# The same instructions in other orders on all engines, and a written-out list for the last chunks

### What is the reference?

```python
def reference(x, ...):
    x = x + conv_attention(ln_over_channels(x), ...)   # x: (32, 64, 56, 56)
    t = to_tokens(x)                                   # (32, 3136, 64)
    t = t + moe(ln(t), router_w, w1, b1, w2, b2)
    return from_tokens(t, x)

def conv_attention(x, ...):        # 16x16 queries, 237 pooled keys per image, 8 heads
    q = avg_pool(x, 16); q = q + dwconv3x3(q); q = layernorm(q) @ qw.T
    p = cat([avg_pool(x, n) + dwconv3x3(avg_pool(x, n)) for n in (11, 8, 6, 4)])
    k, v = split(layernorm(p) @ kvw.T)
    o = softmax(q @ k.T * SCALE) @ v @ projw.T + projb
    return bilinear_resize(o, 56, 56)

def moe(tokens, router_w, w1, b1, w2, b2):             # 8 experts, the best 2 per token
    combine = normalised_top2(softmax(tokens @ router_w.T))
    out = tokens
    for e in range(8):
        out = out + combine[:, e:e+1] * (gelu(tokens @ w1[e] + b1[e]) @ w2[e] + b2[e])
    return out
```

### Which lines change?

No instruction is added or removed. The steps of every engine's prologue stand in other orders, and the prologue reaches further on some engines and less far on others. The body of each engine is ordered anew, and is now repeated for offsets 2 to 8 alone; what is left for the last chunks stands in lists of their own. Of the body, the scalar engine now has the first gelu of the next chunk before the two `tokens` copies instead of behind them, the tensor engine has two `second` steps ahead of `resize` and of the last `first`, and SP has `out` three chunks behind the `store` before it instead of two. In the last list the routing (`top`) of chunk 13 and its `rows` stand ahead of more of the work of chunks 11 and 12.

```diff
+LAST = 8
 ...
 ORDER_PE = [ ... in another order ... ]      # also ORDER_ACT, ORDER_DVE, ORDER_POOL, ORDER_SP
 BODY_PE = [
-    ("second", 1, 3), ("centre2", 4), ("first", 2, 2), ("first", 2, 3), ("first", 2, 4), ("rows", 3), ("open", 2),
-    ("first", 2, 5), ("first", 2, 6), ("resize", 5), ("first", 2, 7), ("second", 2, 0), ("second", 2, 1),
-    ("first", 3, 0), ("first", 3, 1), ("back", 4), ("second", 2, 2),
+    ("first", 2, 2), ("first", 2, 3), ("first", 2, 4), ("rows", 3), ("first", 2, 5), ("open", 2), ("first", 2, 6),
+    ("second", 2, 0), ("second", 2, 1), ("resize", 5), ("first", 2, 7), ("first", 3, 0), ("first", 3, 1), ("back", 4),
+    ("second", 2, 2), ("second", 2, 3), ("centre2", 5),
 ]
 BODY_ACT = [
-    ("square2", 3), ("gelu", 1, 2), ("gelu", 1, 3), ("shares", 2), ("gelu", 1, 4), ("gelu", 1, 5), ("high", 3),
-    ("gelu", 1, 6), ("gelu", 1, 7), ("tokens", 3, 0), ("tokens", 3, 1), ("tanh", 3), ("pair", 3), ("gelu", 2, 0),
-    ("gelu", 2, 1),
+    ("shares", 3), ("gelu", 2, 4), ("gelu", 2, 5), ("gelu", 2, 6), ("high", 4), ("gelu", 2, 7), ("gelu", 3, 0),
+    ("tokens", 4, 0), ("tokens", 4, 1), ("tanh", 4), ("pair", 4), ("gelu", 3, 1), ("square2", 5), ("gelu", 3, 2),
+    ("gelu", 3, 3),
 ]
 BODY_DVE = [
-    ("split_attention", 5), ("y", 1), ("weigh", 2, 0), ("weigh", 2, 1), ("ssq2", 4), ("weigh", 2, 2), ("top", 4, 0),
-    ("weigh", 2, 3), ("top", 4, 1), ("scale_tokens", 4, 0), ("scale_tokens", 4, 1), ("weigh", 2, 4), ("top", 4, 2),
-    ("weigh", 2, 5), ("weigh", 2, 6), ("top", 4, 3), ("top", 4, 4), ("top", 4, 5), ("weigh", 2, 7), ("attention", 5),
+    ("weigh", 1, 6), ("top", 3, 4), ("top", 3, 5), ("weigh", 1, 7), ("attention", 4), ("split_attention", 5), ("y", 1),
+    ("weigh", 2, 0), ("weigh", 2, 1), ("ssq2", 4), ("weigh", 2, 2), ("top", 4, 0), ("weigh", 2, 3), ("top", 4, 1),
+    ("scale_tokens", 4, 0), ("scale_tokens", 4, 1), ("weigh", 2, 4), ("top", 4, 2), ("weigh", 2, 5), ("top", 4, 3),
 ]
 BODY_POOL = [
-    ("gap", 2), ("expert_shares", 2), ("scale", 3), ("low", 3),
+    ("scale", 4), ("low", 4), ("gap", 4), ("expert_shares", 4),
 ]
 BODY_SP = [
-    ("spread", 4, 2), ("spread", 4, 3), ("store", 5), ("out", 3), ("spread", 5, 0), ("spread", 5, 1),
+    ("spread", 3, 0), ("spread", 3, 1), ("spread", 3, 3), ("spread", 3, 2), ("store", 4), ("out", 1),
 ]
+TAIL_PE = [
+    ("first", 11, 2), ("first", 11, 3), ("open", 11), ("rows", 12), ("first", 11, 4), ("second", 11, 0),
+    ("first", 11, 5), ("first", 11, 6), ("first", 11, 7), ("second", 11, 1), ("first", 12, 0), ("second", 11, 2),
+    ("rows", 13), ("first", 12, 1), ("second", 11, 3), ("first", 12, 2), ("back", 13), ("first", 12, 3), ("open", 12),
 ...
+]
+TAIL_DVE = [
+    ("top", 12, 4), ("weigh", 10, 6), ("top", 12, 5), ("weigh", 10, 7), ("attention", 13), ("y", 10), ("weigh", 11, 0),
+    ("weigh", 11, 1), ("ssq2", 13), ("top", 13, 0), ("top", 13, 1), ("top", 13, 2), ("weigh", 11, 2), ("top", 13, 3),
+    ("top", 13, 4), ("top", 13, 5), ("weigh", 11, 3), ("weigh", 11, 4), ("scale_tokens", 13, 0), ("weigh", 11, 5),
 ...
+]
+TAIL_SP = [
+    ("out", 10), ("spread", 12, 0), ("spread", 12, 1), ("spread", 12, 2), ("store", 13), ("spread", 12, 3),
+    ("spread", 13, 0), ("spread", 13, 1), ("spread", 13, 2), ("spread", 13, 3), ("out", 12), ("out", 11), ("out", 13),
+]
 ...
         def repeated(steps):
-            return [(s[0], c + s[1], *s[2:]) for c in range(ENTRY, ALL + 3) for s in steps if c + s[1] < ALL]
+            return [(s[0], c + s[1], *s[2:]) for c in range(ENTRY, LAST + 1) for s in steps]
 ...
-            stage1_pe(ORDER_PE + repeated(BODY_PE))
+            stage1_pe(ORDER_PE + repeated(BODY_PE) + TAIL_PE)
```

More of the change, by code:

```diff
@@ L157 @@
[L157 to L166, removed]
@@ L167 @@
-    ("open", 3), ("second", 3, 0), ("second", 3, 1), ("first", 3, 6), ("first", 3, 7), ("resize", 6), ("first", 4, 0),
-    ("first", 4, 1), ("back", 5), ("second", 3, 2),
+    ("center", 0, 0), ("center", 0, 1), ("center", 0, 2), ("center", 0, 3), ("center", 0, 4), ("normalize", 0, 0),
+    ("normalize", 0, 1), ("center", 0, 5), ("center", 0, 6), ("normalize", 0, 2), ("normalize", 0, 3),
+    ("center", 1, 0), ("normalize", 0, 4), ("normalize", 0, 5), ("normalize", 0, 6), ("center", 1, 1),
+    ("center", 1, 2), ("center", 1, 3), ("normalize", 1, 0), ("center", 1, 4), ("center", 1, 5), ("center", 1, 6),
@@ new lines @@
+    ("pv", 1, 0, 0), ("exp", 1, 1, 3), ("exp", 1, 1, 4), ("resize", 1), ("exp", 1, 1, 5), ("back", 0), ("pv", 1, 0, 1),
+    ("centre2", 1), ("exp", 1, 1, 6), ("rows", 0), ("exp", 1, 1, 7), ("open", 0), ("pv", 1, 1, 0), ("pv", 1, 1, 1),
+    ("resize", 2), ("first", 0, 0), ("first", 0, 1), ("back", 1), ("first", 0, 2), ("centre2", 2), ("first", 0, 3),
+    ("rows", 1), ("second", 0, 0), ("first", 0, 4), ("resize", 3), ("first", 0, 5), ("second", 0, 1), ("first", 0, 6),
+    ("second", 0, 2), ("first", 0, 7), ("back", 2), ("first", 1, 0), ("first", 1, 1), ("centre2", 3), ("second", 0, 3),
@@ new lines @@
+    ("first", 1, 2), ("first", 1, 3), ("rows", 2), ("first", 1, 4), ("open", 1), ("first", 1, 5), ("second", 1, 0),
+    ("first", 1, 6), ("second", 1, 1), ("first", 1, 7), ("first", 2, 0), ("oproj", 1), ("back", 3), ("resize", 4),
+    ("first", 2, 1), ("first", 2, 2), ("centre2", 4), ("first", 2, 3), ("rows", 3), ("first", 2, 4), ("second", 1, 2),
+    ("second", 1, 3), ("first", 2, 5), ("first", 2, 6), ("open", 2), ("resize", 5), ("second", 2, 0), ("first", 2, 7),
+    ("first", 3, 0), ("back", 4), ("second", 2, 1), ("first", 3, 1), ("centre2", 5), ("first", 3, 2), ("first", 3, 3),
@@ L169 @@
+    ("second", 2, 2), ("second", 2, 3), ("rows", 4), ("first", 3, 4), ("first", 3, 5), ("first", 3, 6), ("open", 3),
+    ("second", 3, 0), ("second", 3, 1), ("resize", 6), ("first", 3, 7), ("first", 4, 0), ("first", 4, 1), ("back", 5),
+    ("second", 3, 2), ("second", 3, 3), ("centre2", 6),
 ]
 ORDER_ACT = [
-    ("sq", 0, 0), ("stat", 0, 0), ("sq", 0, 1), ("sq", 0, 2), ("stat", 0, 1), ("stat", 0, 2), ("sq", 0, 3),
-    ("sq", 0, 4), ("sq", 0, 5), ("stat", 0, 3), ("sq", 0, 6), ("stat", 0, 4), ("stat", 0, 5), ("sq", 1, 0),
@@ L184 @@
[L184 to L193, removed]
@@ L194 @@
-    ("tokens", 3, 0), ("tokens", 3, 1), ("gelu", 2, 1), ("tanh", 3), ("pair", 3), ("gelu", 2, 2), ("gelu", 2, 3),
-    ("square2", 4), ("shares", 3), ("gelu", 2, 4), ("gelu", 2, 5), ("gelu", 2, 6), ("high", 4), ("gelu", 2, 7),
-    ("gelu", 3, 0), ("tokens", 4, 0), ("tokens", 4, 1), ("tanh", 4), ("pair", 4), ("gelu", 3, 1),
+    ("prob", 0, 1, 3), ("split", 1), ("prob", 0, 1, 4), ("val", 1), ("prob", 0, 1, 5), ("prob", 0, 1, 6), ("qk", 1, 0),
+    ("prob", 0, 1, 7), ("osum", 0, 1), ("recip", 0, 0), ("qk", 1, 1), ("recip", 0, 1), ("prob", 1, 0, 0),
@@ new lines @@
+    ("prob", 1, 0, 1), ("prob", 1, 0, 2), ("prob", 1, 0, 3), ("prob", 1, 0, 4), ("prob", 1, 0, 5), ("square2", 0),
+    ("prob", 1, 0, 6), ("prob", 1, 0, 7), ("prob", 1, 1, 0), ("prob", 1, 1, 1), ("prob", 1, 1, 2), ("high", 0),
+    ("prob", 1, 1, 3), ("prob", 1, 1, 4), ("share_exp", 0), ("tokens", 0, 0), ("tokens", 0, 1), ("prob", 1, 1, 5),
+    ("osum", 1, 0), ("square2", 1), ("prob", 1, 1, 6), ("shares", 0), ("prob", 1, 1, 7), ("gelu_table", 0, 0),
+    ("high", 1), ("osum", 1, 1), ("gelu", 0, 0), ("tanh", 1), ("pair", 1), ("tokens", 1, 0), ("tokens", 1, 1),
@@ new lines @@
+    ("gelu", 0, 1), ("gelu", 0, 2), ("square2", 2), ("shares", 1), ("gelu", 0, 3), ("gelu", 0, 4), ("gelu", 0, 5),
+    ("high", 2), ("gelu", 0, 6), ("gelu", 0, 7), ("tokens", 2, 0), ("tokens", 2, 1), ("tanh", 2), ("pair", 2),
+    ("gelu", 1, 0), ("square2", 3), ("gelu", 1, 1), ("gelu", 1, 2), ("shares", 2), ("gelu", 1, 3), ("gelu", 1, 4),
+    ("gelu", 1, 5), ("high", 3), ("tanh", 3), ("gelu", 1, 6), ("pair", 3), ("tokens", 3, 0), ("tokens", 3, 1),
+    ("gelu", 1, 7), ("gelu", 2, 0), ("gelu", 2, 1), ("square2", 4), ("gelu", 2, 2), ("shares", 3), ("gelu", 2, 3),
@@ L197 @@
+    ("gelu", 2, 4), ("gelu", 2, 5), ("high", 4), ("gelu", 2, 6), ("gelu", 2, 7), ("gelu", 3, 0), ("tokens", 4, 0),
+    ("tokens", 4, 1), ("tanh", 4), ("pair", 4), ("gelu", 3, 1), ("square2", 5), ("gelu", 3, 2), ("gelu", 3, 3),
+    ("shares", 4), ("gelu", 3, 4), ("gelu", 3, 5), ("high", 5), ("gelu", 3, 6), ("gelu", 3, 7), ("tokens", 5, 0),
+    ("tanh", 5), ("pair", 5), ("tokens", 5, 1), ("gelu", 4, 0), ("gelu", 4, 1), ("square2", 6), ("gelu", 4, 2),
+    ("gelu", 4, 3),
 ]
 ORDER_DVE = [
-    ("ssq", 0, 0), ("ssq", 0, 1), ("xn", 0, 0), ("xn", 0, 1), ("ssq", 0, 2), ("xn", 0, 2), ("ssq", 0, 3),
@@ new lines @@
+    ("qk", 1, 0), ("max", 1, 0, 0), ("max", 1, 0, 1), ("max", 1, 0, 2), ("max", 1, 0, 3), ("den", 0, 1),
+    ("max", 1, 0, 4), ("max", 1, 0, 5), ("qk", 1, 1), ("max", 1, 0, 6), ("max", 1, 0, 7), ("router", 0, 0),
+    ("max", 1, 1, 0), ("add", 1, 0), ("max", 1, 1, 1), ("oall", 0), ("split_attention", 0), ("max", 1, 1, 2),
+    ("max", 1, 1, 3), ("attention", 0), ("max", 1, 1, 4), ("max", 1, 1, 5), ("max", 1, 1, 6), ("max", 1, 1, 7),
```

(43 more changed lines are left out.)

126 lines of the change are left out of this document (53 added, 73 removed).

### What does the profiler show before the change?

How to read it: one execution, slowest core, us unless ns; L and a number is a source line. 1 busy time by engine, 2 the same in 40 slices (tenths; PEclk the granted TensorE clock), 3 DMA queues, 4 the chain that set the end, 5 groups by cost and what they waited for, 6 DMA issues and landing times.

```text
span 277.1 us, 4765 instructions; the slowest of 8 cores (267.9 to 277.1 us)
## 1 busy us (share of the span) xinstructions
PE 236.0 (85%) x1380; PEld 164.1 (59%) x1380; DVE 194.5 (70%) x478; ACT 169.8 (61%) x388; POOL 113.9 (41%) x228
## 2 busy tenths in 40 slices
PE   3788277958978989789889999969998999999875
PEld 3677275846455865555556667555675766765541
DVE  0455792599448565369688989858889889888653
ACT  0644874365395136687835787755775877877742
POOL 6001785067103003546654365443453555555200
PEclk9999778965599555899999999999999999999999
DMA  6999300000000000054947568675685663762771
GB/s 125 278 304 324 123 1 0 2 0 1 0 2 0 2 0 1 5 154 125 232 117 265 146 163 222 153 222 162 220 197 177 231 218 120 272 239 93 276 269 64
DMA packets 16065, 38.16 MB, mean 138 GB/s; under 512 B 3028, under 2 KB 7988, under 8 KB 15800
## 3 DMA queue, kind: packets, MB, share of 16 engines
q1 hardware_dynamic: 16040, 37.86, 45.6%
HBM read 34.20 MB, written 3.65 MB: 137 GB/s over the span
## 4 chain that ended last, share of the span: by engine, by line
PE 24%; DMA 19%; DVE 16%; issue 16%; POOL 14%; ACT 7%; SPq 2%; DVEq 0%; POOLq 0%; ACTq 0%
DMA prob<-rows 10%; DMA early<-rows 5%; POOL rstd L1443 4%; DMA poolm<-in_k_pool 4%; DVE negmax L1088 3%; PE ps L703 3%; POOL uts L1450 3%; DVE early L977 3%; PE ps L601 3%; DVE prob L1426 3%; PE ps L530 3%; PE ps L537 2%; PE ps L576 2%; PE ps L1202 2%; PE ps L1255 2%
## 5 line engine op out<-in xcount | busy, mean ns | idle before, releaser
L1333 ACT ACTIVATE ps<-ps,b 128x448 f32<-128x448 f32 x112 | 63.2, 602 | 8.0 <-PE ps L1255 7.8
L1255 PE MATMUL ps<-us,w1h 128*128 128x448 f32 x112 | 44.8, 400 | 8.7 <-DVE prob L1426 7.9
L1277 PE MATMUL ps<-prob,w 128*64 128x448 f32 x224 | 48.5, 552 | 0.0
L1255 PE MATMUL ps<-us,w1l 128*128 128x448 f32 x112 | 40.9, 365 | 0.0
L1426 DVE TENSOR_TENSOR prob<-ps,prob 128x448 f32<-128x448 f32 x56 | 33.3, 618 | 10.0 <-ACT ps L1333 3.8
L1426 DVE TENSOR_TENSOR prob<-ps,early 128x448 f32<-128x448 f32 x56 | 33.1, 617 | 4.6 <-DMA early<-rows 2.7
L1255 PEld LDWEIGHTS ps<-us,w1h 128*128 128x128 f32 x112 | 21.0, 188 | 25.9 <-issue 24.3
L576 PE MATMUL ps<-center,xp 128*112 128x128 f32 x112 | 19.9, 344 | 15.1 <-DVE xn L1040 10.6
L1450 POOL TENSOR_TENSOR uts<-sq,uts 112x512 fp32r<-112x512 f32 x14 | 18.3, 1310 | 22.8 <-ACT uts L1306 22.8
L576 PEld LDWEIGHTS ps<-center,xp 128*112 128x112 f32 x112 | 17.8, 234 | 16.4 <-issue 11.7
L892 ACT ACTIVATE prob<-ps 119x512 f32<-119x512 f32 (+1 forms) x32 | 17.6, 596 | 13.0 <-PE ps L537 12.9
(11 more groups left out here) (134 smaller groups left out, 447.3 us busy)
## 6 DMA issues: line engine op xcount, KB each, us to landing
early<-rows SPq DMA_DIRECT2D x28, 448.0 KB, 6.2
prob<-rows SPq DMA_DIRECT2D x28, 448.0 KB, 6.4
xp<-in_x SPq DMA_DIRECT2D x14, 224.0 KB, 8.1
out_x<-xp SPq DMA_DIRECT2D x14, 224.0 KB, 2.2
prob<-in_k_resize SPq DMA_DIRECT2D x1, 1792.0 KB, 13.2
poolm<-in_k_pool SPq DMA_DIRECT2D x1, 1015.0 KB, 11.0
den<-parts_rows SPq DMA_DIRECT2D x4, 128.0 KB, 6.2
rows<-exact SPq DMA_DIRECT2D x28, 14.0 KB
```

The source lines that it names most:

```text
L1255: i = pe.matmul(bank(P_Z[u % 4], 128, CHUNK), w[:, 128 * e:128 * e + 128], us[:, c % RING, b, :], start=(w is w1h), stop=(w is w1l))
L1277: pe.matmul(ps[C * b:C * b + C, P_Y, 0:CHUNK], w2[:, e, :], hidc[:, u % HIDC, :], start=False, stop=(e == EPAIRS - 1), skip_group_check=Tr ...
L1333: act.activation(z, z, ACT.Gelu, bias=b1[:, u // 2:u // 2 + 1]).then_inc(hid_ready, 1)
```

### How long did it take before?

| what | value |
|---|---|
| time, median of 3 runs | 275.11 us (274.36 to 275.82) |
| profiled execution, slowest core (core 1) | span 277.1 us |
| the other cores of that execution | 267.9 to 275.8 us |
| busy: PE, DVE, ACT, POOL | 236.0, 194.5, 169.8, 113.9 us (85, 70, 61, 41%) |
| PE busy in 215 to 230 us, and in 260 to 277 us | 15.00 of 15 us, and 12.50 of 17 us |
| granted clock in 60 to 80, 80 to 100, 100 to 120 us | 0.62, 0.72, 0.68; 1.00 from 120 to 260 us |

### What was predicted before the run?

With work unchanged, only gaps could close or open, and the tensor engine set the pace in the expert stage. From 275.1 us it took 2 (body) and 1.8 (tail), prologue nothing: about 271.3 us, range 266.5 to 276 us.

### Faster or slower?

Run time went up by 3.6%.

The kernel after takes 284.88 us (283.75 to 285.88); before it took 275.47 us in the same rounds (274.36 to 277.49). The ratio is 1.036, with an interval of 1.028 to 1.043: slower by 9.4 us, where 3.8 us less was predicted. In some executions one die's cores have a lower granted clock than the others and the time is some per cent longer; the ratios leave these out, the times are medians of all.

What follows compares the result with a forecast made beforehand.

Steps and rivals of the forecast that it cites:

- The prologue: Start and attention stage, ahead of the expert stage: uncertain effect of the new order, counted as nothing, 3 us either way.
- a blocked engine: Prologue: new order blocks an in-order engine before a step others wait for, adding 5 us, ending at 277 us.
- the three waits of TensorE that the forecast read: Prologue: TensorE waits 10.6 us for normalised tiles, 4.1 for row maxima, 1.6 for exponentials; no gain counted.
- the low clock: Attention stage: clock is low there, so the forecast couldn't say another order gives a better one; nothing counted.
- The body: Expert stage: gelu ahead of tokens copies saves about half of TensorE's 3.8 us waits for the multiply, 2 us.
- The tail: Last chunks: earlier routing of chunk 13 removes the 1.46 us TensorE wait and some gaps, 1.5 to 2 us.

### Why was the prediction wrong?

Predicted were 271.3 us, with 0.67 for faster; measured were 284.88 us against 275.47, slower by 3.6% (2.8 to 4.3%), 8.9 us above the top of the range.

**The main cause is TensorE's clock in the attention stage.** The new order of the start and of the attention keeps TensorE at the lower of its two clocks (a granted clock of 0.50, which is 1.2 GHz of 2.4) for 60.5 us between 40 and 130 us, median of the cores, instead of 44.4 us. TensorE's busy time grew from 236.0 to 253.1 us on the slowest core with the same 1380 matmuls, and from 237.0 to 248.6 us in the median, nearly all of it ahead of the first gelu. The first gelu, where the expert stage begins, moved from 122.0 to 127.7 us. The rate is read without any change of order: in the kernel before, core 4 spent 20.4 us more at half clock than core 3 in the same execution and reached its first gelu 5.9 us later, 0.29 us per us. Within the kernels that were measured, each with its eight cores, one common slope gives 0.30, so 16.1 us more at half clock are an estimated 4.9 of the 5.7 us. The two cores had finished their normalised tiles at almost the same time, 50.2 and 50.9 us, so it is not a late start that makes half clock long; their first exponentials came at 63.3 and 66.8 us.

That the order brings the early fall was shown from both sides. With only the first 55 us of the old kernel in the new order, the time rose by 1.2% (0.5 to 1.9%), the clock fell at 47 to 50 us on seven of eight cores and the first gelu came at 127.0 us; on the eighth core the same order kept its clock until 58.2 us and had its first gelu at 122.6 us. The granted clocks of all its executions were as low as those of the new kernel: 0.867 to 0.879 against 0.865 to 0.872, with 0.893 to 0.905 in the old one. With the first 55 us of the new kernel put back, the ratio fell from 1.036 to 1.024, again 1.2%, and the clock fell late on seven of eight cores. The old order until 110 us brought the ratio to 1.010, the half clock to 44.4 us and the first gelu to 121.7 us.

Where the 3.6% lie, by the differences between these runs and the two kernels:

| part that was put back to the old order, in turn | ratio to before | share of that part |
|---|---|---|
| nothing (the kernel after) | 1.036 | |
| the first 55 us | 1.024 | +1.2% |
| and on to 110 us, the attention stage | 1.010 | +1.4% |
| and on to the centring of chunk 6 | 0.998 | +1.2% |
| left new: body and last chunks | | -0.2% (-0.6 to +0.3%) |

Each share has an uncertainty of half a per cent to one per cent; the first one was measured twice. The first two, 2.6% or some 7 us, go with the clock: with both put back, half clock is as before, and the estimate above gives the clock 4.9 us. The third is no clock: with half clock as before, the last add of chunk 1 still came 30.9 us after the first gelu, before 27.5 us. Which steps cost these 3 us is open. Two candidates were tried alone: the tanh of chunk 3, before which ScalarE stood 4.1 to 5.0 us on all eight cores and not at all in the old kernel, moved later (ratio 1.021, with the wait gone), and the resize and attention of chunk 2 moved earlier (1.018). Both were slower than the 1.010 that they began from, the second with the clock falling early on four of its cores, so that it is the weaker test.

All this goes by medians over the cores, while the time is that of the slowest one. In the profiled executions the slowest core before had its first gelu at 122.2 us and lost its time behind it, with 76.8 us from the last add of chunk 3 to that of chunk 10; the slowest one after had the longest half clock of all, 71.5 us, and its first gelu at 131.3 us.

Point by point:

- *The prologue was counted as nothing, 3 us either way, with a blocked engine and +5 us as the worst case.* This is the step that failed, twice over: the size was about three times that bound (3.8% by the table, some 10 us), and the mechanism was in the main another. Up to the first gelu TensorE stood less than before, not more: the three waits of TensorE that the forecast read became shorter, 10.6 to 6.9 us, 4.1 to 3.0 and 1.6 to 0.7, on the slowest core of either, and all its idle time ahead of the first gelu fell from 28.3 to 23.9 us in the median, while the stage became longer. Behind the first gelu an engine was indeed blocked, ScalarE before the tanh of chunk 3, but moving that step alone gained nothing. The forecast named the low clock (0.62, 0.72, 0.68 from 60 to 120 us) and took it as given, where it should have asked whether an order can change it, and looked at all eight cores: three of them showed, before any change, the early fall and the late gelu that the new order then gave to all.
- *The body was to give 2 us, by a gelu ahead of the tokens copies.* The mechanism happened: ScalarE's stall before these copies fell from 11.5 to 0.6 us and TensorE's wait for the multiply from 3.8 to 2.1 us. But ScalarE's wait only moved to the gelu, 9.7 us there for the first layer, because TensorE sets the pace (busy 58.55 of 60 us from 200 to 260 us). From the end of chunk 3 to that of chunk 10 the time went from 73.2 to 72.4 us: 0.8 us, where 2 were forecast.
- *The tail was to give 1.8 us, by the earlier routing of chunk 13.* The wait for its spread did go: the profile has no wait of VectorE for that transfer in the last 25 us. Its 1.46 us did not come back, though. From the end of chunk 10 to the end of the kernel the time rose from 28.9 to 30.2 us in the median: the term was -1.8 and measured +1.3. The forecast had read the slowest core alone. VectorE waited for that transfer on three cores of the kernel before (0.7, 0.8 and 1.0 us), which took 29.5 to 30.3 us for this stretch; the other five had no such wait and took 28.7 to 29.1 us. In the new order all eight take 30.2 us. What in the new list costs that is open: TensorE's wait for the multiply there is shorter, 1.0 us where the slowest core had 2.3.
- *Body and tail together* gave nothing: with the new body and last lists alone the kernel took 277.40 us, before 277.12 (ratio 0.994 to 1.003).

The Trainium skill says of this clock ("TensorE: Matmul & The Clock Gate", section "What's actually happening") that there are two states and that "activity releases the throttle". The two states are what the traces show. On activity they say both yes and no. With 18 idle matmuls in the gaps of the old kernel, TensorE was busy 1.82 us instead of 0.13 us from 27 to 33 us on core 3, and the granted clock there was 0.91 instead of 0.62. But core 4 of the kernel before was busy 8.00 of 8 us from 48 to 56 us at a clock of 0.50, and stayed there to 78 us.

The same page of the Trainium skill, in "HAM oscillation — how this bites in real kernels", tells of TensorE being throttled after waits for data. A gap did stand ahead of the fall on that core 4, busy 0.37 of 2 us from 44 to 46 us. It doesn't tell the cores apart, though: from 44 to 48 us cores 3 and 4 were both busy 1.95 of 4 us, and core 3 kept its clock until 55.8 us. And the clock fell earlier in the kernel whose waits were shorter, 6.9 us for 10.6. The measurements decide.

Open stays which steps of the first 55 us bring the early fall. One move of a normalisation matmul was tried in both kernels: put back in the new one it left the early fall on six cores, and made in the old one it left the late fall on all eight. Eighteen idle matmuls in the gaps of the old kernel left the time (ratio 1.000) and the half clock between 40 and 130 us (44.4 us) as they were.
